# Low-rank expert stage and latent attention as one pipeline over 8 groups, with value products in 128x32 tiles

## The chip, the cores and the metric

One Trainium2 chip, one of its cores. The metric is the device time in microseconds of one execution of the whole kernel. All data are 32-bit floats.

## The reference, cut to what matters

The model is two layers on `x` (32 batches, 64 tokens, 512 features) with a second input `ctx_4096` of the same shape. Each layer adds gated attention and then a gated feed-forward part; `norm` is a layer norm without weights.

```python
# layer 0: windowed attention over the features, then low-rank experts
x = x + tanh(g_xattn[0]) * window_attention(norm(x), ctx)
def low_rank(x):                                   # on norm(x)
    logits = x @ route_w.T                         # 8 experts
    topk_v, topk_idx = top_k(logits, 1)
    route_weight = one_hot(topk_idx[..., 0], 8) * topk_v
    h = einsum('bsd,erd->bser', x, A)              # rank 16 per expert
    return einsum('bser,eor->bso', route_weight[..., None] * h, Bw)
# layer 1: grouped-query attention of 64 latents over context and latents
def latent(latents, context):                      # on norm(x), ctx
    hidden = concatenate([context, latents], axis=1)      # 128 tokens a batch
    q = (latents @ Wq.T).reshape(b, 64, 16, 96)
    k = (hidden @ Wk.T).reshape(b, 128, 4, 96)
    v = (hidden @ Wv.T).reshape(b, 128, 4, 96)
    scores = einsum('bkgqd,bksd->bkgqs', q, k) / sqrt(96)  # 4 query heads per k
    out = einsum('bkgqs,bksd->bkgqd', softmax(scores), v)
    return out.reshape(b, 64, 1536) @ Wo.T
# then: a routed and a shared expert layer on norm(x), 16 experts, 2 per token
```

## The kernel before

Tokens lie on partitions: `X` holds the 2048 tokens as 16 tiles of 128 (two batches each) by 512 features, and stays in SBUF. The kernel is a row of stages, each a block of its own in which every engine runs a list of instructions in order and the engines meet by semaphores:

- `window_attention` (line 111). It also projects the keys and values of the context and leaves them in DRAM (`k_rows`, `v_rows`). Its score sums (line 479) are matmuls in 128x32 tiles, four output partition groups in turn.
- `top1_lora` (line 677): the low-rank experts, tile by tile. For each of 16 tiles: normalise, 4 transposes (742), 4 products with routing and rank weights of 136 columns (750), choice of the best expert by chained small VectorE operations (780 to 811), transpose (758), one output product (764), add to `X` (805), moments (791, 797). It has eight PSUM banks, two for each step. It also loads the weights of the next stage.
- `latent_attention` (line 817): a loop of 4 rounds (`OCTETS`) of 8 batches. A round turns its 4 tiles (982), makes keys (989) and the first queries (964) with 512 columns (8 batches x 64 tokens) moving, and then goes through 32 units. A unit is one key head `a` of one batch `b`: scores of its 4 query heads in two matmuls of 128 columns (1005), maximum (1062), exponent with sum (930), normalisation (1067, 1068), transpose (1017), copy (938), value product (1024), and copies of its output into `ot` (1083, 1085). Scores of unit u, transposes of u - 3 and the value product of u - 4 stand in one step of the TensorE list; `fill` (857) puts one other job in many steps: values `V` (956), queries `Q` of the next head, output projection `Y` (973) of one tile and key head.
- The value product has the 96 columns of one head as stationary part, so the output of one of 4 query heads has 96 rows; these are packed into 3 full row tiles by 4 copies a unit. Each projection `Y` sums over one key head only (3 products), and VectorE adds it to `X` (1047), four times a tile.
- All filler jobs of a round share two PSUM banks, `big_ps`, in turn (`at`, 861). TensorE waits before a job until the bank's last content was copied out (`big_free`, 949).
- `route` (line 1102) and `routed` (line 1478): routing, shared and routed experts. `route` waits for `const_in`, loads that latent attention issues (890). It stores the normalised rows to DRAM (1174) from two buffers; before tiles 8 and later VectorE waits for the store of the same buffer (1380).

The square roots for the norms are ScalarE activations with a table of their own; the exponent uses another. ScalarE (`ACT`) copies queries, keys and transposes out of PSUM, VectorE (`DVE`) values, outputs and sums.

## Time and profile before

| | |
|---|---|
| median of 3 runs | 1444.44 us (1442.61 to 1446.72) |
| span of the profiled execution | 1443.8 us |
| mean granted TensorE clock | 0.960 |
| busy: PE, weight loads | 1291.8 us, 750.3 us |
| busy: DVE, ACT, POOL | 857.8 us, 484.0 us, 94.3 us |
| HBM | 71.54 MB read, 31.59 MB written |

The profiled execution has no time of its own beside its span, which lies 0.6 us below the median of the runs. PE is TensorE, PEld its weight loads, DVE VectorE, ACT ScalarE, POOL GpSimd, SP SyncE; a letter q behind an engine is its queue. One f32 matmul is recorded as two passes (two weight loads and two matmuls), a transpose as one. The end of a matmul is modelled, so that shown times of neighbours overlap; how densely they follow is read from their starts. The granted clock is given as a share of full speed.

### The profile page before, as it was taken

To read this page: it belongs to the slowest core of one execution; us is meant where nothing else is said; L and a number is where in the kernel's file an instruction comes from. 1 tells how busy PE (TensorE), PEld (TensorE's weight loads), DVE (VectorE), ACT (ScalarE), POOL (GpSimd) and SP (SyncE) were. 2 spreads that over 40 slices of the span, in tenths; PEclk is the share of its full clock that TensorE was granted. 3 is DMA by queue.
4 is the path that set the end of the run, shared out by engine and by line. 5 is a ranking of instruction groups with operands and counts; after the bars stand their busy time and mean duration, and the time that the engine had idled before them with its cause. 6 is when DMAs were issued, how large, how long until landed. Compare 5 with 4: busy or idle time off the path is not lost. (4 is left out here: it accounts for less than half of the span.)

```text
span 1443.8 us, 20676 instructions
## 1 busy us (share of the span) xinstructions
PE 1291.8 (89%) x6833; PEld 750.3 (52%) x6834; DVE 857.8 (59%) x1689; ACT 484.0 (34%) x1334; POOL 94.3 (7%) x104
## 2 busy tenths in 40 slices
PE   5989979878795989997999799998999798999997
PEld 1454635644552735554555445554555444677753
DVE  5878986998891824674256715582457656222227
ACT  4444233223215323442344233342344220344430
POOL 0000000000000000000000000000000001366620
PEclk9999999999997999998999989998999999999999
DMA  7313053051226330001000100001000291345555
GB/s 271 98 57 97 22 112 88 10 106 43 54 38 171 133 105 1 1 1 44 0 0 0 44 0 0 0 22 22 0 0 0 88 378 58 132 162 170 165 201 219
DMA packets 50952, 112.44 MB, mean 78 GB/s; under 512 B 5568, under 2 KB 26432, under 8 KB 49472
## 3 DMA queue, kind: packets, MB, share of 16 engines
q1 hardware_dynamic: 27776, 59.09, 13.8%
q10 hardware_dynamic: 15424, 27.27, 5.6%
q0 software_dynamic: 7680, 25.17, 5.3%
q8 instruction: 39, 0.64, 0.2%
q14 instruction: 33, 0.27, 0.1%
HBM read 71.54 MB, written 31.59 MB: 71 GB/s over the span
## 5 line engine op out<-in xcount | busy, mean ns | idle before, releaser
L973 PE MATMUL big_ps<-wo_sb,ot 128*128 128x512 f32 (+1 forms) x408 | 176.4, 570 | 7.6 <-DVE ot L1085 7.6
L930 ACT ACTIVATE probs<-s_ps,npeak 128x128 f32<-128x128 f32 x256 | 91.8, 363 | 270.0 <-PE p_ps L1017 230.3
L964 PE MATMUL big_ps<-ht,wq_sb 128*128 128x512 f32 x384 | 171.4, 592 | 0.0
L595 DVE TENSOR_TENSOR prod<-q_sb,k_sb 128x2048 f32<-128x2048 f32 x64 | 142.3, 2286 | 18.2 <-PE s_ps L479 13.0
L609 DVE TENSOR_TENSOR prod<-S,v_h 128x2048 f32<-128x2048 f32 x64 | 141.9, 2284 | 10.9 <-PE o_ps L496 6.9
L496 PE MATMUL o_ps<-prod,ident 64*64 64x256 f32 x2048 | 122.4, 393 | 21.2 <-issue 11.0
L1062 DVE TENSOR_REDUCE npeak<-s_ps 128x2 f32<-128x256 f32 x128 | 54.4, 425 | 110.9 <-PE s_ps L1005 107.1
L496 PEld LDWEIGHTS o_ps<-prod,ident 64*64 64x64 f32 x2048 | 79.7, 139 | 64.6 <-issue 18.7
L973 PEld LDWEIGHTS big_ps<-wo_sb,ot 128*128 128x128 f32 x408 | 72.4, 190 | 70.4 <-issue 65.8
L964 PEld LDWEIGHTS big_ps<-ht,wq_sb 128*128 128x128 f32 x384 | 70.1, 190 | 74.7 <-issue 74.7
L1083 DVE COPY ot<-o_ps 96x192 f32<-96x192 f32 x128 | 44.5, 348 | 88.4 <-PE o_ps L1024 88.1
L1625 PE MATMUL u_ps<-wr,xgt 128*128 x384 | 92.2, 384 | 0.1
L1085 DVE COPY ot<-o_ps 32x64 f32<-32x64 f32 x384 | 84.6, 220 | 5.1
L1005 PEld LDWEIGHTS s_ps<-kt,qt 96*128 96x128 f32 x512 | 76.8, 191 | 20.4 <-issue 8.7
L1184 POOL DMA_INDIRECT xg<-xn_rows,tok_of x4 | 4.1, 1030 | 1222.4 <-DVE tok_of L1464 1221.5
L1024 PE MATMUL o_ps<-probs_t,v 128*96 128x256 f32 x256 | 78.5, 388 | 5.3 <-ACT probs_t L938 2.5
L1005 PE MATMUL s_ps<-kt,qt 96*128 96x128 f32 x512 | 78.3, 275 | 5.5 <-ACT qt L910 5.5
L1047 DVE SCALAR_TENSOR_TENSOR X<-big_ps,tg,X 128x512 f32 (+1 forms) x68 | 48.9, 719 | 56.6 <-PE big_ps L973 56.4
L479 PE MATMUL s_ps<-prod,sel_sb 128*32 128x512 f32 x512 | 62.7, 625 | 20.8 <-DVE prod L595 20.7
L1684 DVE TENSOR_TENSOR up_sb<-u_ps,xt 128x256 f32<-128x256 f32 x48 | 20.4, 425 | 98.1 <-PE u_ps L1625 98.1
L1625 PEld LDWEIGHTS u_ps<-wr,xgt 128*128 128x128 f32 x384 | 70.2, 193 | 8.8 <-issue 1.0
L1017 PEld LDWEIGHTS p_ps<-ident,probs 128*128 128x128 f32 x256 | 35.4, 141 | 50.8 <-issue 49.3
(254 smaller groups left out, 1917.6 us busy)
## 6 DMA issues: line engine op xcount, KB each, us to landing
wr<-in_w_routed ACTq DMA_DIRECT2D x4, 3072.0 KB, 20.8
wr<-z_rows SPq DMA_DIRECT2D x8, 1024.0 KB, 12.1
back<-o_sb SPq DMA_DIRECT2D x20, 256.0 KB, 5.8
v_h<-padded SPq DMA_DIRECT2D x8, 544.0 KB, 7.0
padded<-v_sb SPq DMA_DIRECT2D x16, 264.0 KB, 2.7
cond<-in_ctx ACTq DMA_DIRECT2D x16, 256.0 KB, 2.7
ct<-in_ctx_t ACTq DMA_DIRECT2D x16, 256.0 KB, 2.7
out<-X SPq DMA_DIRECT2D x8, 512.0 KB, 2.9
```

Of the source, the lines that this page charges most:

```text
L479: last = nc.tensor.matmul(s_ps[row:row + 32, half, :], sel[:, i % 2, :], products[:, 2 * half:2 * half + 2, th * HALF:(th + 1) * HALF], st ...
L496: last = nc.tensor.matmul(o_ps[d % 2][64 * c:64 * c + 64, r, 0:HALF], ident[rows, rows], products[rows, 2 * pair + c, :], start=(part == 0 ...
L595: nc.vector.tensor_tensor(prod[:, job % SLOTS, :].rearrange("p (w t) -> p w t", w=WQ), q_sb[:, s, :].unsqueeze(1).to_broadcast([P, WQ, DIM ...
L609: nc.vector.tensor_tensor(prod[:, job % SLOTS, :].rearrange("p (w t) -> p w t", t=HALF), S[:, g % 2, 8 * part:8 * part + 8, :], windows(v_ ...
L930: nc.scalar.activation(probs[:, u % 3, g2, :], s_ps[u % 2][:, g2 * P:(g2 + 1) * P], ACT.Exp, bias=npeak[:, u % 3, g2:g2 + 1], accum_out=to ...
L964: last = nc.tensor.matmul(ps[:, :], wq_sb[:, c, (a * HC + k) * P:(a * HC + k + 1) * P], ht[:, c, :, :], start=(c == 0), stop=(c == CH - 1))
L973: last = nc.tensor.matmul(ps[:, part], ot[:, a % 2, c, k * P:(k + 1) * P], wo_sb[:, a * HC + c, part], start=(c == 0), stop=(c == HC - 1))
L1005: last = nc.tensor.matmul(s_ps[u % 2][:, g2 * P:(g2 + 1) * P], qt[:, a % 2, b, 2 * g2:2 * g2 + 2], kt[:, a, b // 2, b % 2 * 2:b % 2 * 2 + ...
L1024: nc.tensor.matmul(o_ps[w % 2][0:HD1, 0:2 * P], v[:, w % OB, w // OB * HD1:(w // OB + 1) * HD1], probs_t[:, w % 2, :], start=True, stop=Tr ...
L1062: nc.vector.tensor_reduce(npeak[:, u % 3, :], s_ps[u % 2][:, 0:2 * P].rearrange("p (g s) -> p g s", g=2), AX_X, ALU.max, negate=True).then ...
L1085: last = nc.vector.tensor_copy(ot[HD1:P, a % 2, c, t], heads[c * PIECE:(c + 1) * PIECE, HC])
L1625: last = nc.tensor.matmul(u_ps[m % 2][:, 0:2 * INTER], xgt[:, m % 2, c, :], wr[:, bass.ds(e, 1), c * 2 * INTER:(c + 1) * 2 * INTER], start ...
```

## The change

`top1_lora` and `latent_attention` become one block, `lora_and_latent`, without loops: 128 units in a row, in 8 groups of 4 batches (2 tiles, 16 units). The order within a unit's slot is written out. While the units of group g run, the jobs put between them (`fillers`) are the low-rank stage and the turning of group g + 2, keys, values and queries of group g + 1, and the output projection of tiles 2g - 1 and 2g. `ahead` lists what is done before the first unit: the low-rank stage of groups 0 and 1, and keys, values and queries of group 0. All these jobs use the two banks `big_ps` in turn.

Units now go batch by batch (four key heads of one batch, then the next batch). The value product is made once a batch (`weigh`): for each of 3 pieces of 32 value columns and each of 4 key heads a matmul with 32 stationary columns and 256 moving ones, which writes 32 partitions of the output. The output thereby comes packed by piece, two copies a batch take it out, and the rows of the output weights are reordered to suit (`by_piece`). The projection of a tile sums all 12 products in one bank, in three parts of 4 in three slots, and is added to `X` once.

Keys and queries have 256 moving columns (4 batches x 64) instead of 512; two products share a bank. The transposes of the probabilities follow the scores by 2 units instead of 3. Variance and square root are computed by group (slots 10 and 11), on the two tiles of one group. The choice of the expert is 6 small operations and two of 128 columns for two tiles together. The key and value weights that window attention used are kept (`kv_stack`) instead of loaded again, and the two largest constants of routing (`late`) are loaded at the start of `route`.

```diff
-OCTETS = 4
-OB = BATCH // OCTETS
-OT_TILES = TILES // OCTETS
+NG = 8
+NB = BATCH // NG
+GU = NB * KV
+UNITS = NG * GU
...
-        wk_sb, wv_sb = sb("wk0_sb", [P, CH, KV * HD1]), sb("wv0_sb", [P, CH, KV * HD1])
...
-def top1_lora(nc, X, route_a, bw, desc_in, tg, ident, bn, mv, rstd, weights, weights_in):
+def lora_and_latent(nc, X, k_rows, v_rows, wk_sb, wv_sb, route_a, bw, desc_in, wq, wo, tg, ident, bn, mv, rstd,
+                    consts, const_in):
...
+        xn1, xn2 = sb("xn1", [P, 2, DIM]), sb("xn2", [P, 2, DIM])
...
+        ht = sb("ht", [P, 2, CH, 2 * P])
+        kt = sb("kt", [HD1, 2, KV, NB // 2, 4, TOK])
+        v = sb("v", [P, 2, NB, KV * HD1])
+        qt = sb("qt", [HD1, 2, NB, QH, TOK])
+        ot = sb("ot", [P, 2, HC, G, P])
...
+        big_ps, s_ps, p_ps, o_ps = banks("big_ps"), banks("s_ps"), banks("p_ps"), banks("o2_ps")
+
+        def fillers(g, s):
+
+            n, m = g + 1, g + 2
+            at_slot = {0: [("V", n, 0), ("LT", m, 0)], 1: [("LT", m, 1), ("Q", n, 0)], 2: [("K", n, 0)],
+                       3: [("K", n, 1), ("LH", m)], 4: [("Y", 2 * g - 1, 0)], 5: [("Y", 2 * g - 1, 1)],
+                       6: [("Y", 2 * g - 1, 2)], 7: [("LW", m), ("Q", n, 1)], 8: [("V", n, 1), ("LO", m, 0)],
+                       9: [("Q", n, 2), ("LO", m, 1)], 10: [("Q", n, 3)], 11: [("Q", n, 4)], 12: [("Y", 2 * g, 0)],
+                       13: [("Y", 2 * g, 1), ("T", m, 0)], 14: [("Y", 2 * g, 2)], 15: [("T", m, 1), ("Q", n, 5)]}
+            return [job for job in at_slot[s] if (job[1] >= 0 if job[0] == "Y" else job[1] < NG)]
+
+        ahead = [("LT", 0, 0), ("LT", 0, 1), ("LH", 0), ("LT", 1, 0), ("LT", 1, 1), ("LW", 0), ("LH", 1), ("LO", 0, 0),
+                 ("LO", 0, 1), ("LW", 1), ("LO", 1, 0), ("LO", 1, 1), ("T", 0, 0), ("T", 0, 1), ("V", 0, 0), ("K", 0, 0),
+                 ("K", 0, 1), ("V", 0, 1)] + [("Q", 0, p) for p in range(6)] + [("T", 1, 0), ("T", 1, 1)]
+        jobs = ahead + [job for u in range(UNITS) for job in fillers(u // GU, u % GU)]
+        jobs += [("Y", TILES - 1, part) for part in range(3)]
+        at, ended = {}, {}
+        for job in jobs:
+            use = job[:2] if job[0] == "Y" else job
+            at.setdefault(use, len(at))
+            if use == job or job[2] == 2:
+                ended[use] = len(ended) + 1
...
+        def freed(engine, use):
+
+            engine.wait_ge(big_free[at[use] % 2], at[use] // 2 + 1)
...
+            load_keys(0)
+            load_values(0)
+            sp.dma_start(wo_sb[:], wo).then_inc(wo_in, 16)
+            load_keys(1)
+            load_values(1)
+            for dst, src in consts:
+                sp.dma_start(dst[:], src).then_inc(const_in, 16)
+            for n in range(2, NG):
+                sp.wait_ge(scored, GU * (n - 1))
+                load_keys(n)
+                sp.wait_ge(pv_done, 2 * NB * (n - 1))
+                load_values(n)
...
+            def deviation(n):
+                act.wait_ge(var_ready, n + 2)
+                nc.scalar.activation(rstd[:, 2 * n:2 * n + 2], rstd[:, 2 * n:2 * n + 2], ACT.Sqrt).then_inc(std_ready, 1)
...
+            def take_queries(n, p):
+                ps, free = done(act, ("Q", n, p))
+                mine = ps[:, :].rearrange("p (j b t) -> p j b t", j=2, b=NB)
+                heads = [k // HC * G + k % HC for k in (2 * p, 2 * p + 1)]
+                nc.scalar.activation(qt[:, n % 2, :, heads[0]:heads[1] + 1:heads[1] - heads[0], :].rearrange("p b j t -> p j b t"),
+                                     mine[0:HD1], ACT.Copy, scale=HD1 ** -0.5)
+                for j in range(2):
+                    a, c = divmod(2 * p + j, HC)
+                    last = nc.scalar.activation(qt[c * PIECE:(c + 1) * PIECE, n % 2, :, a * G + HC, :], mine[HD1:P, j],
+                                                ACT.Copy, scale=HD1 ** -0.5)
+                last.then_inc(free, 1)
...
+            for u in range(UNITS + 2):
+                g, s = u // GU, u % GU
+                if u < UNITS:
+                    exponents(u)
+                if u >= 2:
+                    take_turned(u - 2)
+                if u < UNITS:
+                    if s == 11 and g + 2 < NG:
+                        deviation(g + 2)
+                    for job in fillers(g, s):
+                        if job[0] in takes:
+                            takes[job[0]](*job[1:])
...
+            def bank(use):
+
+                n = at[use]
+                if n >= 2:
+                    pe.wait_ge(big_free[n % 2], n // 2)
+                return big_ps[n % 2]
...
+            def queries(n, p):
+                if (n, p) == (0, 0):
+                    pe.wait_ge(wq_in, 16)
+                for i in range(2):
+                    freed(pe, ("T", n, i))
+                ps = bank(("Q", n, p))
+                for j in range(2):
+                    k = 2 * p + j
+                    for c in range(CH):
+                        last = nc.tensor.matmul(ps[:, j * 2 * P:(j + 1) * 2 * P], wq_sb[:, c, k * P:(k + 1) * P],
+                                                ht[:, n % 2, c, :], start=(c == 0), stop=(c == CH - 1))
+                last.then_inc(big_done, 1)
...
+            def project(t, part):
+                ps = big_ps[at[("Y", t)] % 2]
+                if part == 0:
+                    if t == 0:
+                        pe.wait_ge(wo_in, 16)
+                    pe.wait_ge(o_ready, 4 * t + 4)
+                    bank(("Y", t))
+                for k in range(4 * part, 4 * part + 4):
+                    last = nc.tensor.matmul(ps[:, :], ot[:, t % 2, k // G, k % G, :], wo_sb[:, k, :],
+                                            start=(k == 0), stop=(k == HC * G - 1))
+                if part == 2:
+                    last.then_inc(big_done, 1)
+
+            def scores(u):
+                g, b, a = u // GU, u // KV % NB, u % KV
+                if u % GU == 0:
+                    for use in [("K", g, 0), ("K", g, 1), ("Q", g, 4), ("Q", g, 5)]:
+                        freed(pe, use)
+                    pe.wait_ge(ctx_in[g % 2], 128 * (g // 2 + 1))
...
+            def weigh(B):
+                n, b = B // NB, B % NB
+                pe.wait_ge(pt_ready, KV * B + KV)
+                freed(pe, ("V", n, b // 2))
+                for half, pieces in enumerate(((0, 1), (2,))):
+                    if B >= 1:
+                        pe.wait_ge(o_ready, 2 * B - 1 + half)
+                    for i, j in enumerate(pieces):
+                        for a in range(KV):
+                            d = a * HD1 + j * PIECE
+                            last = nc.tensor.matmul(o_ps[half][a * PIECE:(a + 1) * PIECE, i * 2 * P:(i + 1) * 2 * P],
+                                                    v[:, n % 2, b, d:d + PIECE], probs_t[:, B % 2, a, :], start=True, stop=True)
+                    last.then_inc(pv_done, 1)
...
+            for job in ahead:
+                does[job[0]](*job[1:])
+            for u in range(UNITS + 3):
+                if u < UNITS:
+                    scores(u)
+                if 2 <= u < UNITS + 2:
+                    turn_probs(u - 2)
+                if u < UNITS:
+                    for job in fillers(u // GU, u % GU):
+                        does[job[0]](*job[1:])
+                if u >= 6 and (u - 6) % KV == 0:
+                    weigh((u - 6) // KV)
+            for part in range(3):
+                project(TILES - 1, part)
...
+            def take_values(n, i):
+                ps, free = done(dve, ("V", n, i))
+                if n >= 2:
+                    dve.wait_ge(pv_done, 2 * (NB * (n - 2) + 2 * i + 2))
+                V.tensor_copy(v[0:TOK, n % 2, 2 * i, :], ps[0:TOK, 0:KV * HD1])
+                V.tensor_copy(v[TOK:P, n % 2, 2 * i + 1, :], ps[TOK:P, 0:KV * HD1]).then_inc(free, 1)
...
+            def take_outputs(B):
+                t, half = B // 2, slice(B % 2 * TOK, (B % 2 + 1) * TOK)
+                if t >= 2:
+                    done(dve, ("Y", t - 2))
+                for k, pieces in enumerate((slice(0, 2), slice(2, 3))):
+                    dve.wait_ge(pv_done, 2 * B + 1 + k)
+                    n = pieces.stop - pieces.start
+                    V.tensor_copy(ot[:, t % 2, pieces, :, half],
+                                  o_ps[k][:, 0:n * 2 * P].rearrange("p (j h t) -> p j h t", j=n, h=G)).then_inc(o_ready, 1)
...
+            choose(0)
+            choose(1)
+            add_lora(0, 0)
+            add_lora(0, 1)
+            variance(0)
+            add_lora(1, 0)
+            add_lora(1, 1)
+            latents(0)
+            variance(1)
+            latents(1)
+            take_values(0, 0)
+            take_values(0, 1)
+            lora_input(2, 0)
+            lora_input(2, 1)
+            for u in range(UNITS + 4):
+                g, s = u // GU, u % GU
+                n, m = g + 1, g + 2
+                if u < UNITS:
+                    peak(u)
+                if 1 <= u <= UNITS:
+                    normalise_probs(u - 1)
+                if u >= 7 and (u - 7) % KV == 0:
+                    take_outputs((u - 7) // KV)
+                if u >= UNITS:
+                    continue
+                if s in (0, 8) and n < NG:
+                    take_values(n, s // 8)
+                if s == 4 and m < NG:
+                    choose(m)
+                if s == 6 and g >= 1:
+                    add(2 * g - 1)
+                if s == 7 and g >= 1:
+                    freed(dve, ("Y", 2 * g - 1))
+                    moments(2 * g - 1)
+                if s in (8, 9) and m < NG:
+                    add_lora(m, s - 8)
+                if s == 10 and m < NG:
+                    variance(m)
+                if s == 12 and m < NG:
+                    latents(m)
+                if s == 14:
+                    add(2 * g)
+                if s == 15:
+                    freed(dve, ("Y", 2 * g))
+                    moments(2 * g)
+                if s in (14, 15) and g + 3 < NG:
+                    lora_input(g + 3, s - 14)
+            add(TILES - 1)
+            freed(dve, ("Y", TILES - 1))
+            moments(TILES - 1)
...
+            for dst, src in late:
+                sp.dma_start(dst[:], src).then_inc(late_in, 16)
...
+            pe.wait_ge(late_in, 32)
             up(0)
             up(1)
...
```

## Rows read from the trace of the kernel before

**Rows 1.** The page, busy time of each engine with its share of the span.
```profile
PE 1291.8 (89%) x6833; PEld 750.3 (52%) x6834; DVE 857.8 (59%) x1689; ACT 484.0 (34%) x1334; POOL 94.3 (7%) x104
```

**Rows 2.** Timeline, low-rank stage begins: start, length, engine, line, [idle before it].
```profile
458.06 0.17 DVE L102 TENSOR_SCALAR rstd<-mv 128x16 f32<-128x16 f32 x1 [2.50 <-PEq L118]
...
463.07 1.00 DVE L108 TENSOR_SCALAR xn<-X,mv,rstd 128x512 f32<-128x512 f32 x2 [3.27 <-DMA desc<-in_desc]
```

**Rows 3.** Timeline, end of the latent attention.
```profile
1141.23 0.17 DVE L102 TENSOR_SCALAR rstd<-mv 128x16 f32<-128x16 f32 x1 [0.34 <-PEq L821]
```

**Rows 4.** Busy time by stretch: length, engines (count), PEclk, DMA share, GB/s.
```profile
670.00:827.00 157.00, 146.71 (x526) 82.86 (x526) 81.42 (x257) 54.83 (x195) 0.00 (x0) 0.97 0.04 10
```

**Rows 5.** Timeline of PE in latent attention, in the middle of a round.
```profile
710.75 2.75 PE L956 MATMUL big_ps<-wv_sb,ht 128*128 128x384 f32 x8
713.34 0.38 PE L1017 MATMUL p_ps<-ident,probs 128*128 128x128 f32 x2
713.55 0.61 PE L1005 MATMUL s_ps<-kt,qt 96*128 96x128 f32 x4
714.00 3.60 PE L964 MATMUL big_ps<-ht,wq_sb 128*128 128x512 f32 x8
717.43 0.38 PE L1017 MATMUL p_ps<-ident,probs 128*128 128x128 f32 x2
717.65 0.59 PE L1024 MATMUL o_ps<-probs_t,v 128*96 128x256 f32 x2
718.09 0.61 PE L1005 MATMUL s_ps<-kt,qt 96*128 96x128 f32 x4
```

**Rows 6.** Timeline of PE in the routed experts, products of 256 columns.
```profile
1300.14 1.89 PE L1625 MATMUL u_ps<-wr,xgt 128*128 x8
```

**Rows 7.** Timeline of PE in the low-rank stage, two tiles' rank products.
```profile
475.10 1.09 PE L750 MATMUL h_ps<-ra_sb,xt 128*128 128x136 f32 x8
...
477.54 1.09 PE L750 MATMUL h_ps<-ra_sb,xt 128*128 128x136 f32 x8
```

**Rows 8.** Timeline, first transposes of the second round.
```profile
672.40 4.04 PE L982 MATMUL big_ps<-ident,xn 128*128 128x128 f32 x16 [4.68 <-DVE xn L1056]
```

**Rows 9.** Busy time by stretch, columns as in rows 4: low clock after waits.
```profile
670.00:680.00 10.00, 6.82 (x20) 4.41 (x21) 2.10 (x4) 2.34 (x4) 0.00 (x0) 0.53 0.00 1
465.00:470.00 5.00, 4.29 (x19) 3.74 (x18) 1.50 (x6) 1.49 (x3) 0.00 (x0) 0.50 1.03 435
470.00:475.00 5.00, 4.50 (x26) 3.52 (x26) 2.53 (x11) 1.28 (x4) 0.00 (x0) 0.75 0.98 418
```

**Rows 10.** Waits of PE: who waited for whom, us in total, times, longest.
```profile
PE s_ps L1005 <- ACT qt L910: 5.5, 4, 1.4
```

**Rows 11.** Timeline of PE in window attention, into and out of 128x32 tiles.
```profile
97.99 3.64 PE L479 MATMUL s_ps<-prod,sel_sb 128*32 128x512 f32 x32
...
101.56 1.12 PE L447 MATMUL w_ps<-xn,w 128*128 128x512 f32 x2
```

**Rows 12.** Groups by line, 513:1142: busy, mean ns | idle before.
```profile
L1085 DVE COPY ot<-o_ps 32x64 f32<-32x64 f32 x384 | 84.6, 220 | 5.1
...
L1083 DVE COPY ot<-o_ps 96x192 f32<-96x192 f32 x128 | 44.5, 348 | 88.4 <-PE o_ps L1024 88.1
...
L1041 DVE COPY v<-big_ps 64x384 f32<-64x384 f32 x16 | 8.8, 550 | 19.6 <-PE big_ps L956 19.6
...
L916 ACT ACT_TABLE_LOAD x4 | 5.1, 1283 | 0.1
```

**Rows 13.** Timeline of PE, a unit with nothing put into it.
```profile
802.05 0.61 PE L1005 MATMUL s_ps<-kt,qt 96*128 96x128 f32 x4
...
803.51 0.61 PE L1005 MATMUL s_ps<-kt,qt 96*128 96x128 f32 x4
```

**Rows 14.** Timeline, routing: first store of rows, and the reuse of its buffer.
```profile
1145.01 0.36 SPq L1174 DMA_DIRECT2D xn_rows<-xn  x1
...
1153.18 1.91 DVE L108 TENSOR_SCALAR xn<-X,mv,rstd 128x512 f32<-128x512 f32 x4
```

591 lines of the change are left out of this document (218 added, 373 removed).

## The prediction

> **What bounds the kernel now.** I read the page's busy shares first: TensorE (PE) is busy 89% of the span, VectorE 59%, ScalarE 34% [rows 1]. Then the stretches. The change touches only two stages, the low-rank experts and the latent attention, which run from 458.06 us, where the first variance is read, to 1141.23 us, where routing reads the next one [rows 2, 3]: 683.2 us. In one whole round of the attention loop (157 us) PE is busy 146.7 us at a granted clock of 0.97, VectorE 81.4, ScalarE 54.8 [rows 4]. So TensorE bounds it, and the question is how much of 683.2 us is matmul work and how much is waiting or half clock.
>
> The timeline prices the work. A matmul in f32 is two passes; the shown time of a group runs some 0.17 us past the start of the next, so I take start to start: eight passes of 384 columns 2.59 us (0.324 each), eight of 512 3.43 (0.429), one unit's scores 0.45, its two transposes 0.215 (0.11 each), its value product 0.44 [rows 5]. Eight passes of 256 columns, in a later stage, take 1.89 - 0.16 = 1.73, or 0.216 each [rows 6]. One tile of the low-rank stage repeats every 2.44 us [rows 7]. With the counts in the code: low-rank 16 x 2.44 = 39.0; transposes of the latents 64 x 0.11 = 7.0; keys 96 x 0.429 = 41.2; queries 384 x 0.429 = 164.7; values 128 x 0.324 = 41.5; scores 128 x 0.45 = 57.6; turning probabilities 128 x 0.215 = 27.5; value products 128 x 0.44 = 56.3; output projection 360 x 0.429 + 48 x 0.216 = 164.8. Sum 599.6. The other 83.6 us are fill and drain: PE starts the low-rank stage late, and each round begins cold. The round at 672 starts after 4.68 us of idle, at a clock of 0.53 [rows 8, 9]; in each round the copy of the queries holds the first scores 1.4 us [rows 10].
>
> **The change, part by part.**
> *Work.* Groups of 4 batches halve the columns of keys and queries and double the passes: 192 x 0.216 = 41.5 and 768 x 0.216 = 165.9, together 1.5 more. Projection: all whole tiles, 384 x 0.429 = 164.7. Low-rank stage, transposes, values, scores: same passes.
> *Value products.* Per batch, 12 matmuls (24 passes of 256 columns) in 128x32 tiles stand for 4 matmuls (8 passes). In one array one after the other that is 24 x 0.216 = 5.18 us against 4 x 0.44 = 1.76. The window stage has this tile form: 32 passes of 512 columns end 3.64 us after their start, less the last tail 3.47, or 0.108 a pass, a quarter of 0.429 [rows 11]. So four tiles run side by side, and the new order (four values of a, four partition groups in turn) is the same. 5.18 / 4 = 1.29. Going back to the whole array costs 0.09: the last narrow pass starts at 101.04, the next whole one at 101.56, 0.52 against 0.43 [rows 11]; I charge it twice, 1.47 a batch, 47.0 in all, against 56.3. Ends: 1.3 and 5.2.
> The Trainium skill (TensorEngine Tiling (Array Packing), Tiling Modes) says that a change of tiling mode drains the engine: a rule against this change, as the old products needed no such change. The row agrees that something is lost, and has it at 0.09, not at the whole tail; the rival below prices the whole one.
> New sum: 39.0 + 7.0 + 41.5 + 165.9 + 41.5 + 57.6 + 27.5 + 47.0 + 164.7 = 591.7, 7.9 less.
> *VectorE.* Four copies a unit (44.5 + 84.6 us in all) [rows 12] become two a batch, roughly 32 x 1.0. It gains some 95 us, and none counts: VectorE is not late now. The low-rank choice (6 small operations, chained) moves into slots of the pipeline beside 3.4 us of matmuls; same for normalising and moments.
> *ScalarE.* The square root of each group (6 in the loop) needs its table and then the exponent's again, 1.28 each [rows 12], 2.6 us in slot 11. Cover: the scores two units on need those exponents, two slots of some 4.2 us (591.7 less the parts outside, over 128). Cost 0; without cover 6 x 2.6 = 15.
> *Waits of the new pipeline.* (a) Start. The first input can be turned at once, where now PE waits with VectorE for the weights until 463.07 [rows 2], but ranks, choice, output, variance and a second normalisation of group 0 form one chain on two banks. Walking it (ranks at half clock 3.6 us, as the clock is 0.50 to 470 and full only in the middle of 470 to 475 [rows 9]; choice 1.9; two moments 1.8; adds 0.75) latents begin to be turned at about 483 (480 to 486): 25 us, of which 9.8 is work. Then transposes, values, keys and queries of group 0, 32.9 us of work, plus some 4.5 for a first part at half clock, as in [rows 9]. Slot 0 at 520; waiting 19.7. (b) Each of the next 7 groups: its last queries are computed in slot 15 and its first scores wait for ScalarE to copy them. That is the 1.38 us idle of [rows 10] plus the unhidden tail, 1.55: 7 x 1.55 + 0.7 for group 0 = 11.6. Cost 0 if hidden, 3 each at worst. (c) Two banks serve all fillers. A bank is asked for again after one job; this is short only where that job is a transpose: in slot 1, values wait for two copies of 0.55 [rows 12] against 1.1 us of cover. 0.3 a group; with margin 3 in all (0 to 35, see below). (d) 13 slots have no filler (3 in the first group, 10 in the last). Nearest row: a unit without filler repeats in 1.46 us [rows 13]; new matmul work 0.45 + 0.215 + 1.47/4 = 1.03. 13 x 0.4 = 5. (e) End: one chain of exponent, normalisation, transpose, product and copy before the last 24 passes, then add and moments: 6.
> Sum of waits 19.7 + 11.6 + 3 + 5 + 6 = 45.3, against 83.6.
> *DMA.* Keys' and values' weights are not loaded again; queries' weights, 3 MB, are needed at about 499; before, they and 4.5 MB more were under way from 459, at a DMA share of 0.98 [rows 9], so nothing there is waited for. Keys and values of group n are loaded a whole group (75 us) ahead. SyncE's queue in routing starts with 1.8 MB of late weights. Behind them stand the stores of normalised rows: the first is issued at 1145.01, and VectorE reuses its buffer at 1153.18 [rows 14]. With the load ahead it lands some 2 to 5 us later, and that chain feeds PE. I charge 2.5 (0 to 6).
>
> **The sum.** 591.7 + 45.3 = 637.0 against 683.2: -46.2; routing +2.5; 1443.8 - 43.7 = 1400.1 for the profiled span. The median of the runs shown, 1444.44, is 0.6 above that span: 1401.
>
> **Rivals.**
> *Narrow tiles one after the other* (the change does not do what it says; the slower side). Price 32 x (5.18 - 1.47) = 119: 1520. It decides once a batch's products cost 1.47 + 43.7/32 = 2.8 us. For: both operands change with each matmul. Against: [rows 11].
> *Bank hand-over shows.* ScalarE and VectorE reach each copy in order, behind exponents and peaks of the same slot. If five places a group (slots 1, 1, 9, 10, 15) each show 1 us, 7 x 5 = 35: 1436. Against: both engines are under 55% busy [rows 4].
> *Table loads show.* +15: 1416. For: the lag from exponent to transpose is 2 units, not 3.
> *Better than walked.* Start at full clock (-5), boundary half hidden (-6), routing free (-2.5), empty slots free (-3): 1384.
>
> *Every tile change costs the whole tail.* 0.17 instead of 0.09 at 64 changes: +5, 1406. For: the narrow rows have four tiles to empty. Against: [rows 11], measured into the next whole pass. That is what the skill's sentence on draining would give here.
>
> **How the numbers follow.** Forecast 0.66; whole tail 0.06; table loads 0.08; hand-over 0.07; better 0.09; narrow tiles in series 0.04. The likeliest case alone has the bounds of (a) to (e) added by halves: 1388 to 1414. The range takes in the whole tail, the table loads and the better case and leaves out the other two: 1382 to 1420. A measurement of this kernel can tell about 0.3%, 4.3 us, from no change. Faster by more: all but the series case and the far end of the hand-over, 0.95; within 0.01; slower 0.04.
>
> **What would show it.** Stretch 458 to routing's first variance: about 637 us. Work: 256-column passes at 0.216; a batch's 24 narrow passes within 1.5 us of start to start. Waits: one idle of about 1.4 us on scores after each group's query copy, no other PE idle over 0.5 us in groups 1 to 6, granted clock 1.0 there; first scores at about 520. In routing, the second set of four normalisations later by 2 to 3 us against the stage's start. Wrong if the narrow passes start 0.2 us apart, if slots average over 4.6 us, or if PE waits after the square roots.

## The result, and the profile after

| | us |
|---|---|
| before, median of 4 runs | 1444.4 |
| after, median of 4 runs | 1423.3 (1422.99 to 1427.89) |
| ratio, 95% interval | 0.9851 (0.9823 to 0.9879) |
| predicted | 1401 (1382 to 1420) |
| span of the profiled run after, itself 1427.9 | 1426.1 |

The kernel became 21 us faster, where 43 were forecast; the time lies 3 us outside the range. The profiled run is the slowest of the four; its window stage alone ended some 3 us later than in the profile of before, so what follows is measured from the stage's own start.

Timeline of VectorE in the kernel after: where the merged stage starts and where routing starts, as [rows 2, 3] show them for before.

```profile
460.81 0.17 DVE L103 TENSOR_SCALAR rstd<-mv 128x16 f32<-128x16 f32 x1 [2.47 <-PEq L119]
...
1123.53 0.17 DVE L103 TENSOR_SCALAR rstd<-mv 128x16 f32<-128x16 f32 x1 [0.55 <-PEq L683]
...
1135.44 1.91 DVE L109 TENSOR_SCALAR xn<-X,mv,rstd 128x512 f32<-128x512 f32 x4
```

The two stages take 662.7 us, against 683.2 before and 637.0 forecast: 25.7 of the gain forecast for them is missing. From 1123.53 to the end of the span are 302.6 us, as before (1443.8 - 1141.2). The buffer of normalised rows is used again 11.91 us after routing's start (1135.44), against 11.95 before [rows 3, 14], so the late weights cost nothing, where 2.5 had been charged.

The page's busy times, and the waits of TensorE in the merged stage (engine, tile, line, waited for: us in total, times, longest):

```profile
PE 1289.3 (90%) x7801; PEld 818.0 (57%) x7802; DVE 730.4 (51%) x1187; ACT 507.2 (36%) x1414; POOL 94.0 (7%) x104
```

```profile
PE s_ps L965 <- ACT qt L816: 12.4, 7, 1.8
...
PE p_ps L975 <- DVE probs L1093: 7.6, 9, 1.8
...
PE big_ps L951 <- DVE ot L1082: 1.5, 3, 0.5
...
PE big_ps L879 <- DVE v L1069: 1.4, 6, 0.4
```

VectorE lost 127 us of work against [rows 1], and TensorE's waits inside the pipeline come to some 23 us. Seven are the stop at each group's boundary. Timeline of TensorE around the fourth group's start:

```profile
735.97 3.60 PE L951 MATMUL big_ps<-wo_sb,ot 128*128 128x512 f32 x8
739.50 1.50 PE L988 MATMUL o_ps<-probs_t,v 128*32 128x256 f32 x24
740.93 0.71 PE L965 MATMUL s_ps<-kt,qt 96*128 96x128 f32 x4
...
742.14 3.62 PE L939 MATMUL big_ps<-ht,wq_sb 128*128 128x256 f32 x16
747.53 0.68 PE L965 MATMUL s_ps<-kt,qt 96*128 96x128 f32 x4 [1.77 <-ACT qt L816]
...
748.27 4.43 PE L916 MATMUL big_ps<-wv_sb,ht 128*128 128x384 f32 x8
```

The 24 narrow passes take 1.43 us from start to start; then the last queries, the stop of 1.77, and eight passes of 384 columns in 4.43 us where 2.75 is their length at full clock [rows 5]. The granted clock says why (columns as in rows 4):

```profile
748.00:750.00 2.00, 2.00 (x7) 1.25 (x7) 0.92 (x3) 1.07 (x5) 0.00 (x0) 0.57 0.00 0
750.00:752.00 2.00, 2.00 (x5) 1.11 (x4) 0.00 (x0) 0.00 (x0) 0.00 (x0) 0.57 0.00 0
752.00:754.00 2.00, 1.81 (x13) 1.27 (x12) 1.21 (x3) 0.58 (x1) 0.00 (x0) 1.00 0.00 0
```

The first scores of the eight groups start at 522.93, 591.65, 668.74, 747.53, 826.34, 905.12, 982.25 and 1053.13. The full groups whose boundary is followed by half clock (the lower level, 1.2 GHz) repeat in 78.8 us (668 to 905), those where it is not in 77.1. The slots average 4.69 us (600.6 over 128), above the 4.6 that the prediction had named as a sign of being wrong. The last group and its tail, 1053.13 to 1123.53, take 70.4. Their end in the timeline of TensorE, and the clock there:

```profile
1099.95 0.39 PE L975 MATMUL p_ps<-ident,probs 128*128 128x128 f32 x2
1101.16 0.44 PE L975 MATMUL p_ps<-ident,probs 128*128 128x128 f32 x2 [0.83 <-DVE probs L1093]
1103.42 0.69 PE L975 MATMUL p_ps<-ident,probs 128*128 128x128 f32 x2 [1.82 <-DVE probs L1093]
1104.57 2.79 PE L988 MATMUL o_ps<-probs_t,v 128*32 128x256 f32 x24 [0.46 <-ACT probs_t L832]
1107.91 13.34 PE L951 MATMUL big_ps<-wo_sb,ot 128*128 128x512 f32 x24 [0.55 <-DVE ot L1082]
```

```profile
1104.00:1107.00 3.00, 2.54 (x25) 0.99 (x24) 0.36 (x1) 0.37 (x1) 0.00 (x0) 0.50 0.00 0
...
1110.00:1113.00 3.00, 3.00 (x4) 1.11 (x4) 0.00 (x0) 0.00 (x0) 0.00 (x0) 0.50 0.00 0
```

The last products take 2.79 us instead of 1.50, the last projection 13.34 instead of 24 x 0.429 = 10.3. VectorE's side of the 1.82 us:

```profile
1101.02 1.02 DVE L1082 COPY ot<-o_ps 128x512 f32<-128x512 f32 x2
1101.96 0.68 DVE L1046 BATCH_NORM_STATS2 bn<-X 128x6 f32<-128x512 f32 x1
1102.67 0.18 DVE L1047 BATCH_NORM_AGGREGATE mv<-bn 128x2 f32<-128x6 f32 x1
1102.77 0.13 DVE L1092 RECIPROCAL total<-total 128x2 f32<-128x2 f32 x1
1102.94 0.42 DVE L1093 TENSOR_TENSOR probs<-probs,total 128x256 f32<-128x256 f32 x1
```

Copies of value products and the moments of a finished tile stand between two normalisations. In slots with a projection TensorE has work meanwhile. In the first group it is the choice of the expert, eight VectorE operations from 541.25 to 542.9, that stands ahead of a normalisation in a slot without projection:

```profile
543.89 0.69 PE L975 MATMUL p_ps<-ident,probs 128*128 128x128 f32 x2 [1.49 <-DVE probs L1093]
544.51 2.66 PE L988 MATMUL o_ps<-probs_t,v 128*32 128x256 f32 x24
```

### The profile page after: what moved, and what is told of

Its sections match the earlier page's. It is cut to its first block and busy times, and to the rows that moved or that the text cites. A ratio compares the mean times of both kernels' runs of the same rounds, so it can differ in the third digit from the quotient of the medians.

```text
span 1426.1 us, 20949 instructions
## 1 busy us (share of the span) xinstructions
PE 1289.3 (90%) x7801; PEld 818.0 (57%) x7802; DVE 730.4 (51%) x1187; ACT 507.2 (36%) x1414; POOL 94.0 (7%) x104
## 5 line engine op out<-in xcount | busy, mean ns | idle before, releaser
L951 PE MATMUL big_ps<-wo_sb,ot 128*128 128x512 f32 x384 | 175.4, 601 | 1.5 <-DVE ot L1082 1.5
L939 PE MATMUL big_ps<-ht,wq_sb 128*128 128x256 f32 x768 | 173.4, 380 | 0.2
L939 PEld LDWEIGHTS big_ps<-ht,wq_sb 128*128 128x128 f32 x768 | 142.6, 190 | 19.3 <-issue 1.4
L496 PE MATMUL o_ps<-prod,ident 64*64 64x256 f32 x2048 | 122.3, 393 | 21.5 <-issue 11.0
L965 PEld LDWEIGHTS s_ps<-kt,qt 96*128 96x128 f32 x512 | 72.6, 192 | 47.7 <-issue 43.4
L965 PE MATMUL s_ps<-kt,qt 96*128 96x128 f32 x512 | 82.8, 284 | 12.4 <-ACT qt L816 12.4
L384 ACT COPY o_sb<-o_ps 128x512 f32<-128x512 f32 x32 | 18.7, 584 | 123.6 <-PE o_ps L496 112.2
L812 ACT ACTIVATE qt<-big_ps 96x512 f32<-96x512 f32 x48 | 28.4, 592 | 92.6 <-PE big_ps L939 92.6
L975 PE MATMUL p_ps<-ident,probs 128*128 128x128 f32 x256 | 51.1, 282 | 7.6 <-DVE probs L1093 7.6
L1093 DVE TENSOR_TENSOR probs<-probs,total 128x256 f32<-128x256 f32 x128 | 54.3, 425 | 4.4
L916 PE MATMUL big_ps<-wv_sb,ht 128*128 128x384 f32 x128 | 51.5, 553 | 2.0 <-ACT ht L798 2.0
```

The source lines that it names most:

```text
L496: last = nc.tensor.matmul(o_ps[d % 2][64 * c:64 * c + 64, r, 0:HALF], ident[rows, rows], products[rows, 2 * pair + c, :], start=(part == 0 ...
L916: last = nc.tensor.matmul(ps[:, 0:KV * HD1], ht[:, n % 2, c, i * P:(i + 1) * P], wv_sb[:, c, :], start=(c == 0), stop=(c == CH - 1))
L939: last = nc.tensor.matmul(ps[:, j * 2 * P:(j + 1) * 2 * P], wq_sb[:, c, k * P:(k + 1) * P], ht[:, n % 2, c, :], start=(c == 0), stop=(c == ...
L951: last = nc.tensor.matmul(ps[:, :], ot[:, t % 2, k // G, k % G, :], wo_sb[:, k, :], start=(k == 0), stop=(k == HC * G - 1))
L965: last = nc.tensor.matmul(s_ps[u % 2][:, g2 * P:(g2 + 1) * P], qt[:, g % 2, b, a * G + 2 * g2:a * G + 2 * g2 + 2, :], kt[:, g % 2, a, b // ...
L1093: V.tensor_tensor(probs[:, w % 3], probs[:, w % 3], over(total[:, w % 3, :], P), ALU.mult).then_inc(normed, 1)
```

## Experiments

The theory after these readings: the pipeline works as meant, and what is missing is (1) the stop at each boundary and half clock behind some of them, and (2) a last group with too few matmuls, whose pauses bring half clock too. Rivals: the half clock has another cause; or VectorE and ScalarE hold the period; and the narrow products might be short for a reason other than the one in the prediction. Each run is compared with the kernel before on the same chip, and the ratio is to it. The differences in us are between medians as measured, on different chips, where the kernel before took 1444.4 to 1447.6 us. The ratio of the changed kernel itself is known to 0.3%, 4 us. So a difference to the changed kernel of less than some 5 us is not settled by time, and there the trace has to show it.

**The queries moved early.** The last queries go from slot 15 to slot 11, the next values' first tile from slot 0 to the slot 15 before it, and the rest moves up.

```diff
... (entries of `at_slot`; the lists of what is done ahead and VectorE's `take_values` follow them)
-0: [("V", n, 0), ("LT", m, 0)], 1: [("LT", m, 1), ("Q", n, 0)], 2: [("K", n, 0)],
-3: [("K", n, 1), ("LH", m)], 7: [("LW", m), ("Q", n, 1)],
-9: [("Q", n, 2), ("LO", m, 1)], 10: [("Q", n, 3)], 11: [("Q", n, 4)], 15: [("T", m, 1), ("Q", n, 5)]
+0: [("K", n, 1), ("LT", m, 0)], 1: [("LT", m, 1), ("Q", n, 0)], 2: [("K", n, 0)],
+3: [("Q", n, 1), ("LH", m)], 7: [("LW", m), ("Q", n, 2)],
+9: [("Q", n, 3), ("LO", m, 1)], 10: [("Q", n, 4)], 11: [("Q", n, 5)], 15: [("T", m, 1), ("V", m, 0)]
```

> Each group's last queries are moved from slot 15 to slot 11 (values' first tile and keys' narrow part move to make room), so ScalarE has copied them four slots before the next group's first scores. Everything else is as in the changed kernel (1423.3). Theory (the boundary costs a wait and, after it, some us at half clock): the idle of 1.77 to 1.93 us before the scores of slot 0 is gone seven times (-13), and the value products after it take 2.75 us at most and not 4.43 (-1.7 in four groups, -7); groups repeat in 75 to 76 us instead of 77.1 to 78.8; 1403 to 1410. Rival (the clock falls for another reason, e.g. by the amount of work done before): the wait goes, the half clock stays, 1410. Rival (ScalarE and VectorE are what holds the group's period): no change, 1423.

Measured: 1406.35, ratio 0.9724 (0.9709 to 0.9739), 17 us below the changed kernel. Stretches of this kernel, then the same 400 us of the changed one:

```profile
590.00:990.00 400.00, 399.82 (x2203) 281.11 (x2202) 157.59 (x451) 173.28 (x602) 0.00 (x0) 1.00 0.04 12
990.00:1104.00 114.00, 102.38 (x529) 59.50 (x527) 40.54 (x114) 33.75 (x145) 0.00 (x0) 0.93 0.00 1
```

```profile
590.00:990.00 400.00, 388.30 (x2109) 271.29 (x2110) 153.01 (x436) 166.26 (x574) 0.00 (x0) 0.99 0.04 11
```

TensorE is busy 399.8 of 400 us at full clock, so in the middle nothing is left but work, and the rival that VectorE or ScalarE holds the period falls. The stage takes 643.7 us (460.26 to 1103.96), 19.0 less, as the stops (12.4, and seven times 0.15 around them) and three half-clock stretches (3 x 1.7) give.

**The wait filled.** The stop stays, with passes in it that nobody reads.

```diff
...
+                    if u % GU == 0 and u > 0:
+                        x = at[("Q", u // GU, 5)]
+                        pe.wait_ge(big_free[(x - 1) % 2], (x - 1) // 2 + 1)
+                        spare_passes((x - 1) % 2, 4, 2 * P)
                     scores(u)
```

> The boundary is left as it is, but in the wait ahead of each group's first scores eight spare passes of 256 columns (1.73 us) run into a free bank; their result is overwritten and never read. Theory (a stop of TensorE at the boundary is what lets the clock fall): the idle is filled, the first scores come no more than 0.3 us later, and the 1.7 us at half clock behind them are gone: groups repeat in 77.1 us throughout, -5 to -7, about 1417. Rival (the clock has nothing to do with the stop): groups keep their 78.8, the time is 1423 to 1426.

Measured: 1418.55, ratio 0.9812 (0.9798 to 0.9825), 4.8 less. Timeline of TensorE at the boundary of this kernel:

```profile
739.38 3.62 PE L939 MATMUL big_ps<-ht,wq_sb 128*128 128x256 f32 x16
742.84 1.89 PE L958 MATMUL big_ps<-ht,wq_sb 128*128 128x256 f32 x8
744.77 0.68 PE L970 MATMUL s_ps<-kt,qt 96*128 96x128 f32 x4
...
745.51 2.74 PE L916 MATMUL big_ps<-wv_sb,ht 128*128 128x384 f32 x8
```

The scores start 5.39 us after the last queries, as before (747.53 - 742.14), but the next passes take 2.74 and not 4.43, and the granted clock is 1.00 from 590 to 1050. The stop and its clock are separate costs, and the stop causes the second.

**The transpose last.** In slot 15 of the changed kernel the two jobs change places.

```diff
-15: [("T", m, 1), ("Q", n, 5)]
+15: [("Q", n, 5), ("T", m, 1)]
```

> The changed kernel (1423.3) with one pair of jobs in slot 15 swapped: the last queries first, the transpose of the next latents (0.44 us) after them, so that it lies in the wait for ScalarE's copy. The stop at the boundary gets 0.4 shorter (1.33 us where it was 1.77). Theory (a shorter stop spares the clock, as where narrow products lay in it and the stop was 1.20): -3 for the seven waits and -7 for the four to five drops of the clock, about 1413. Rival (1.33 us still lets the clock fall): -3, about 1420.

Measured: 1414.85, ratio 0.9775 (0.9762 to 0.9788), 8.5 less. One of the six stops that are shorter (1.33 or 1.34 each):

```profile
741.73 0.68 PE L965 MATMUL s_ps<-kt,qt 96*128 96x128 f32 x4 [1.34 <-ACT qt L816]
```

The groups repeat in 76.67 us throughout and the clock is 1.00 from 590 to 990. Behind six stops of 1.33 it never fell; behind six of 1.77 to 1.80 between groups in the changed kernel it fell three times. Five other runs here keep this boundary (the last group filled, its tail filled, the moments later, and two of the narrow products); with the changed kernel their traces show the clock fall behind 14 of 36 such stops. In the one whose groups are longest (all in one tile) it fell behind 1 of 6, so the length of the stop does not decide alone. Of the 8.5 us, 2.6 is the shorter stop (6 x 0.44) and 5.1 the three stretches.

**The last group filled.**

```diff
...
+                last, x = u - (UNITS - GU), at[("Q", NG - 1, 5)]
+                if last in (0, 1, 2, 3, 7, 8, 9, 10, 11):
+                    spare_passes(x % 2, 2, 2 * P)
+                if last >= 15:
+                    freed(pe, ("Y", TILES - 3))
+                    spare_passes((x + 1) % 2, 4, 2 * P)
...
+            spare_passes((at[("Q", NG - 1, 5)] + 1) % 2, 6, 2 * P)
             for part in range(3):
                 project(TILES - 1, part)
```

> Only the last group is changed: in the slots without other work four spare passes of 256 columns, in slot 15 and the three after it eight, and twelve before the last projection, all into a bank that nobody reads. Theory (the last group's 13 us over forecast are mostly half clock, which its pauses bring): the value products there take 1.5 us instead of 2.2 to 2.8, the last projection 10.3 instead of 13.3, and the group with its tail gets shorter by 5 to 8 although work is added: 1415 to 1419. Rival (its pauses are the chain of peak, exponent and normalisation alone, the clock costs little): spare passes only fill or lengthen, 1423 to 1430.

Measured: 1425.97, ratio 0.9868 (0.9853 to 0.9883), 2.7 more. A miss in time, though the clock did what was expected. This kernel's last group, then the changed kernel's:

```profile
1050.00:1121.00 71.00, 67.74 (x368) 42.18 (x366) 24.35 (x69) 17.73 (x82) 0.00 (x0) 1.00 0.00 1
```

```profile
1053.00:1121.00 68.00, 60.13 (x292) 31.21 (x292) 22.82 (x66) 17.60 (x82) 0.00 (x0) 0.87 0.00 1
```

80 passes of 0.216, 17.3 us, were put in, and the group with its tail grew by only 1.3 (71.7, was 70.4). TensorE's idle time there went from 7.7 us to 1.0, and the products and the last projection, at full clock, take some 6 less; the dose was too large, above all the 44 passes from slot 15 on, to tell more.

**The tail alone filled**, with passes measured to the waits.

```diff
...
+                if u >= UNITS - 1:
+                    freed(pe, ("Y", TILES - 3))
+                    spare_passes((at[("Q", NG - 1, 5)] + 1) % 2, (2, 4, 1, 0)[u - UNITS + 1], 2 * P)
...
+            spare_passes((at[("Q", NG - 1, 5)] + 1) % 2, 1, 2 * P)
```

> The changed kernel (1423.3) with nothing moved; only the four waits of TensorE between the last slot and the last projection (0.8, 1.8, 0.5 and 0.6 us) are filled with 4, 8, 2 and 2 spare passes of 256 columns into a free bank. The chain of exponent, normalisation, transpose and copy is untouched. Theory (its half clock comes of these waits): last value product 1.5 instead of 2.8 us, last projection 10.4 instead of 13.3: -4 us, 1419. Rival (the clock falls by what lay before, or the projection is slow for another reason): 1423 to 1425.

Measured: 1419.74, ratio 0.9808 (0.9783 to 0.9833), 3.6 less. Timeline of TensorE:

```profile
1097.40 1.50 PE L993 MATMUL o_ps<-probs_t,v 128*32 128x256 f32 x24
1098.83 0.70 PE L958 MATMUL big_ps<-ht,wq_sb 128*128 128x256 f32 x2
1099.67 10.57 PE L951 MATMUL big_ps<-wo_sb,ot 128*128 128x512 f32 x24
```

1.50 and 10.57 where 2.79 and 13.34 stood, with the chain of the other engines unchanged: this part of the tail was clock. The runs are wide apart (1413.6 to 1424.6), but in the trace the stretch from the last product but one to the stage's end is 21.5 us, where it was 25.6. The earlier empty slots of this execution also ran at full clock (products of 1.50 where 2.68 and 2.22 stood), though nothing was filled there: which of them falls to half clock changes from execution to execution.

**The moments later.** In the last group `moments` moves from slots 7 and 15 to slot 9 and to the second slot behind the last.

```diff
...
+                if u == UNITS + 1:
+                    freed(dve, ("Y", TILES - 2))
+                    moments(TILES - 2)
...
-                if s == 7 and g >= 1:
+                if s == (9 if g == NG - 1 else 7) and g >= 1:
...
-                if s == 15:
+                if s == 15 and g < NG - 1:
```

> Only VectorE's order in the last group is changed: the moments of a finished tile no longer follow the copies of value products in the same slot (7 and 15) but come two slots later. Theory: the two waits of 1.6 and 1.8 us of the transposes in slots 9 and behind slot 15 shrink to the 0.4 of other empty slots, -2 to -3 us, to which the clock may add 1: 1419 to 1421. Rival: the next thing on VectorE is late in its place, 1423.

Measured: 1421.42 (1412.5 to 1424.3), ratio 0.9812 (0.9785 to 0.984); 1.9 less, with runs too wide apart to settle it by time alone. The trace does: the wait of 1.82 is 1.02, that of 1.57 is 0.77, and the sum of these waits 6.0 instead of 7.6. They were expected to shrink to 0.4; the copies of outputs still stand ahead.

```profile
1100.61 0.44 PE L975 MATMUL p_ps<-ident,probs 128*128 128x128 f32 x2 [0.83 <-DVE probs L1093]
1102.08 0.44 PE L975 MATMUL p_ps<-ident,probs 128*128 128x128 f32 x2 [1.02 <-DVE probs L1093]
```

**The projections spread out**, with the queries early. Three whole-tile projections are given out in pieces; in the last group:

```diff
...
+            if g == NG - 1:
+                at_slot = {}
+                for slot in range(16):
+                    a, b, t = ((4 + 2 * slot, 6 + 2 * slot, 2 * g - 2) if slot < 4 else
+                               ((3 * slot - 12) // 2, (3 * slot - 9) // 2, 2 * g - 1) if slot < 12 else
+                               (2 * slot - 24, min(2 * slot - 22, 7), 2 * g))
+                    at_slot[slot] = [("Y", t, a, b)]
+            elif g == NG - 2:
+                for slot in (12, 13, 14, 15):
+                    at_slot[slot] = [("Y", 2 * g, slot - 12, slot - 11)]
...
+        tail = {UNITS: (7, 9), UNITS + 1: (9, 10), UNITS + 2: (10, 11)}
...
-                if u >= 7 and (u - 7) % KV == 0:
+                if u >= 7 and (u - 7) % KV == 0 and u != UNITS - 1:
                     take_outputs((u - 7) // KV)
+                if u == UNITS:
+                    take_outputs(2 * TILES - 2)
...
+                if g == NG - 1:
+                    if s in (4, 12):
+                        add(2 * g - 2 + s // 12)
+                    if s in (5, 13):
+                        freed(dve, ("Y", 2 * g - 2 + s // 12))
+                        moments(2 * g - 2 + s // 12)
+                    continue
...
```

> On top of the queries moved early (1406.4): the last three whole-tile projections before the very last are given out in pieces of one to three products over the last 20 slots and the three behind them, so that no slot is without other matmuls, and the moments and copies that stood ahead of a normalisation come after it. No work is added. Theory (the last group's excess is made of waits for the normalisation, some 9 us, and of half clock behind them, some 5): waits of the transposes under 1.5 us in all, the last value product 1.5 instead of 2.8 us, the last projection 10.4 instead of 13.3, granted clock 1.0 to its end; 1391 to 1396. Rival (the end is bound by the chain of exponents and normalisations, whatever lies beside it): 1402 to 1406.

Measured: 1389.14, ratio 0.9602 (0.9589 to 0.9615); the stage takes 625.6 us. Its last part:

```profile
1050.00:1083.00 33.00, 31.05 (x158) 15.04 (x150) 12.78 (x32) 6.39 (x30) 0.00 (x0) 1.00 0.00 1
```

and all that is left of waits for a normalisation, both in the first group, one of 1.5 behind the choice of the expert and one of 0.4:

```profile
PE p_ps L987 <- DVE probs L1107: 1.9, 2, 1.5
```

No work was added or taken away. The edit does two things, though: it spreads the products, and on VectorE it moves sums, moments and the copies of one batch to other slots. The two are not told apart; moving the moments alone gave 1.9. It is 17 us below the run with early queries alone. Its waits for normalisations fell by 7.3 us (9.2 to 1.9), those for copies by 2.0, and the half clock of the last group by 6.1; 15.4 of the stage's 18.1 are so accounted for, the rest is not traced. The rival (the chain binds the end) falls.

**The start warmed**, on top of that: spare passes ahead of the first transpose and in the waits up to the first values.

```diff
...
+            spare_passes(12)
             for job in ahead:
                 does[job[0]](*job[1:])
+                spare_passes({("LT", 1, 1): 6, ("LO", 0, 0): 4, ("LW", 1): 3, ("LO", 1, 1): 6, ("T", 0, 1): 8}.get(job, 0))
```

> On top of the projections spread out (1389.1): spare passes of 128 columns into a bank of scores that is not yet in use, ahead of the stage's first transpose (24) and in its five waits up to the first values (12, 8, 6, 12 and 16). Nothing else is changed. Theory (the stage's first part runs at half clock because of these waits, and it lies on the path to slot 0): ranks 2 instead of 3.5 us, the whole-width product 1.9 instead of 3.6, the first values 2.7 instead of 5.5; slot 0 at 518 or before instead of 523, 1383 to 1386. Rival (that part waits for VectorE and ScalarE, not for TensorE's speed): 1389.

Measured: 1386.55, ratio 0.9569 (0.9553 to 0.9586). Ranks 2.09 us, the wide product 1.95, the first values 2.82, as expected, 5.6 us less in these three, of which 3.4 reach slot 0 (67.4 us behind the window stage's last products, 70.7 without). Then the places mended:

```diff
...
-            spare_passes(12)
+            spare_passes(5)
... (the places and numbers behind each job)
-{("LT", 1, 1): 6, ("LO", 0, 0): 4, ("LW", 1): 3, ("LO", 1, 1): 6, ("T", 0, 1): 8}
+{("LT", 1, 0): 7, ("LW", 0): 2, ("LO", 0, 0): 4, ("LW", 1): 3, ("LO", 1, 1): 7, ("T", 0, 1): 8}
```

> As the run before with spare passes on top of the spread projections (1386.6), but with their places mended: 10 ahead of the first transpose where 24 held it up by 3.0 us, 14 ahead of the second half's last transpose where TensorE still stood 1.55 us, and none where nothing waited (12 there had cost 1.3). Theory (the part up to slot 0 is set by TensorE's clock where the engine is the last to arrive): slot 0 comes 65 us or less behind the window stage's last products, against 70.7 without spare passes and 67.4 in the run before; 1381 to 1385. Rival (VectorE's chain is last there anyway, so mended places give nothing): 1386 to 1387.

Measured: 1386.23, ratio 0.958 (0.9566 to 0.9595): no better. Slot 0 comes 67.2 us behind, not 65. With fewer passes ahead, the ranks ran at half clock again:

```profile
468.64 3.98 PE L901 MATMUL big_ps<-ra_sb,xt 128*128 128x136 f32 x16 [0.88 <-DMA desc<-in_desc]
```

What the mended places gave, the clock took back; and 0.88 us ahead of them is a wait for a DMA. By their ratios the two are 0.3% and 0.2% under the spread kernel; the first interval ends just below the spread kernel's, the second overlaps it.

**The narrow products.** Three runs on the changed kernel. First the same passes in two parts, 16 in one slot and 8 in the next:

```diff
...
-                for half, pieces in enumerate(((0, 1), (2,))):
+                for half, pieces in ((part, ((0, 1), (2,))[part]),):
...
-                    weigh((u - 6) // KV)
+                    weigh((u - 6) // KV, 0)
+                if u >= 7 and (u - 7) % KV == 0:
+                    weigh((u - 7) // KV, 1)
```

> The changed kernel (1423.3) with each batch's value products in two parts: 16 narrow passes in one slot, 8 in the next, with scores, transposes and a filler in whole tiles between them. Same passes, 32 more changes to the narrow tile form and 32 more back. Theory (a change of tile form costs about 0.1 us, going in and coming back): 32 x 0.2 = +6, 1427 to 1431. Rival (the whole tail of 0.17 each time, and narrow rows that must empty four tiles): +11 and more, 1434 and above. Rival (free): 1423.

Measured: 1418.71, ratio 0.9803 (0.9782 to 0.9823): 4.6 faster, where 4 to 8 slower was expected. Two effects, told apart in the trace: the part in slot 15 lies in the stop, which shrinks to 1.20, and behind none of seven such stops does the clock fall; and the work grows. A group repeats in 77.66 us, 76.46 without its stop, against 77.09 - 1.77 = 75.32: 1.14 for four more changes to narrow tiles and back, 0.285 a pair. The theory had 0.2, the whole tail would be 0.34. One of the four lies at the stop, which hides part of it, and single parts show the whole price:

```profile
760.26 1.07 PE L989 MATMUL o_ps<-probs_t,v 128*32 128x256 f32 x16
761.26 0.71 PE L965 MATMUL s_ps<-kt,qt 96*128 96x128 f32 x4
...
765.70 0.64 PE L989 MATMUL o_ps<-probs_t,v 128*32 128x256 f32 x8
766.27 0.71 PE L965 MATMUL s_ps<-kt,qt 96*128 96x128 f32 x4
...
747.33 0.68 PE L965 MATMUL s_ps<-kt,qt 96*128 96x128 f32 x4 [1.20 <-ACT qt L816]
```

16 narrow passes take 1.00 us start to start and 8 take 0.57, so one is 0.054, a quarter of 0.216, and 0.14 is left over each time. With 0.10 more on either side, as around the undivided 24, a change to narrow tiles and back costs 0.34. That is the price of the whole tail: the theory missed it, and the rival named for this run had it.

Second, neighbours in the same tile (in 16 of the 24 passes):

```diff
...
-                    for i, j in enumerate(pieces):
-                        for a in range(KV):
+                    for a in range(KV):
+                        for i, j in enumerate(pieces):
```

> The changed kernel (1423.3) with the two loops around the narrow products of the first half swapped: two products in a row go to the same group of 32 output partitions instead of four different ones in turn. Same products, same results. Theory (tiles run side by side only where neighbours in the queue use different ones): of the 16 passes of that half each product waits for the one before it in its tile, so about half of the overlap goes; the 24 passes take 2.2 to 2.7 instead of 1.5 us, 32 x 0.9 = +25 to +35, about 1453. Rival (the engine looks past the next one, or the tiles take passes from a deeper queue): 1423.

Measured: 1421.85, ratio 0.9819 (0.9805 to 0.9834). The 24 passes take 1.45 us start to start, against 1.43; the theory falls.

```profile
735.85 1.52 PE L988 MATMUL o_ps<-probs_t,v 128*32 128x256 f32 x24
737.30 0.71 PE L965 MATMUL s_ps<-kt,qt 96*128 96x128 f32 x4
```

That left two readings: the tiles don't need neighbours from different groups, or the passes are short by themselves. So, third, all in one tile:

```diff
...
-                            last = nc.tensor.matmul(o_ps[half][a * PIECE:(a + 1) * PIECE, i * 2 * P:(i + 1) * 2 * P],
+                            row = a * PIECE if B == 0 else 0
+                            last = nc.tensor.matmul(o_ps[half][row:row + PIECE, i * 2 * P:(i + 1) * 2 * P],
```

> The changed kernel (1423.3) with all narrow products after the first batch's put into one and the same group of 32 output partitions (three quarters of the attention's value products are lost, the output is not the reference's). Same products, same columns. It follows on the run with the loops swapped. Theory (the 0.060 us of a narrow pass of 256 columns, against 0.216 of a whole one, are four tiles side by side): all 24 passes in one tile take 24 x 0.216 = 5.2 us, 31 batches x 3.7 = +115: about 1538. Rival (a narrow pass is simply as short, whatever lies beside it): 1423.

Measured: 1540.01, ratio 1.0643 (1.0627 to 1.0659).

```profile
748.86 5.37 PE L989 MATMUL o_ps<-probs_t,v 128*32 128x256 f32 x24
754.16 0.71 PE L965 MATMUL s_ps<-kt,qt 96*128 96x128 f32 x4
```

24 passes in 5.30 us, 0.221 each, the price of a whole pass. It is the four tiles side by side that make 1.43, and this is the first rival's 5.18 us, brought about on purpose.

## Why the prediction missed, point by point

- **Direction, bound and narrow tiles: right.** TensorE bounds the stage before and after. 24 passes in 1.43 us were within the 1.5 given, and one tile alone gives 117 us more, near the rival's price of 119.
- **(a) Start: right as a sum.** Slot 0 came 62.1 us after the stage's start, 61.9 forecast (520 - 458.06), half clock included. Two errors cancel in it: the latents began to be turned after 22.7 us and not 25, and from there to slot 0 it took 39.4 and not 37.
- **(b) Boundary: the stop right, what follows it missed.** 1.93 us (5.39 less 16 x 0.216) seven times stand against 1.55, 2.7 in sum. The step that failed is in "what would show it": a granted clock of 1.0 in groups 1 to 6. The prediction charged half clock after the long stops of before [rows 8, 9] and none after short ones; three stretches of 1.7 make 5.1. The filled wait and the swapped jobs showed it.
- **(c) Banks: right.** 1.4 us of waits, 3 charged.
- **(d) Empty slots and (e) end: the largest miss.** Between the last group's first scores and routing lie, by the prediction's prices, 7.2 of scores, 3.87 of transposes and 7.35 of products (two units' transposes and one batch's products are still owed by the group before), 30.9 of projection, 10 x 0.4 and 6: 59.3 us; it took 70.4. The price of 0.4 came from a slot before [rows 13] and holds roughly where VectorE has little to do (0.38 of wait shown). The step that failed is this price for every empty slot, and full clock in them. Where copies and moments stand ahead of a normalisation the waits were 1.57 and 1.82. And against full speed the products lost 1.2, 0.7 and 1.3 us and the last projection 3.0, 6.2 together. (e) had a chain, but at full clock. The runs that filled the tail and spread the projections showed both. In the first group the stretch from 540.40 to 547.10, without other jobs, holds two units' scores and transposes and a batch's products, 2.96 at full clock; it took 6.70, 3.7 more, where 1.2 was charged for this group's empty slots. The prediction had put the choice of the expert "beside 3.4 us of matmuls", and in this group its slot has none.
- **Tile changes: the rival was right.** A batch's products cost 1.63, not 1.47: 1.43 and 0.10 on either side (739.50 less 735.97 is 3.53, not 3.43; the scores behind take 0.55, not 0.45). That is 1.29 of passes and 0.34 for the change and back, the price of "Every tile change costs the whole tail", which had been given 0.06; the forecast itself charged 0.09 each way. 32 x 0.16 = 5.1. The Trainium skill (TensorEngine Tiling (Array Packing), Tiling Modes) says that a change of tiling mode drains the engine. The trace agrees: the split products cost 0.285 a pair in the group's period, one of four partly hidden, and 0.34 where nothing hides it.
- **Table loads, routing:** no wait stands behind the square roots; routing cost 0, not 2.5.

Sum: 2.7 (stops) + 5.1 (clock behind them) + 11.1 (last group and end, five batches' tile changes included) + 4.3 (tile changes of the other 27) + 2.5 (first group's empty slots) = 25.7, as much as is missing; that it comes out to the tenth is luck, as there are small terms of either sign. So the counts of the work and the prices of whole passes held. The clock, the price of an empty slot and that of a tile change did not.

## What to carry to other kernels

Price a short stop of TensorE with what follows it: look for the clock in the stretch behind, and reckon with it at pauses of a dense stream as short as 1.8 us, not only behind the long ones. Put the job whose result is needed first well ahead of it, or at least a short independent job behind it; the swap of two entries gave 8.5 us. A software pipeline's last turn is a stage of its own: keep back work that can be cut in pieces and spread it over the slots that run dry, with VectorE's moments and copies out of the way; together this gave 17 us here, and with the early queries took the kernel to 1389, 4.0% under the one before.
